# Projection biases on TensorE, key rotation from PSUM, three query masks on ScalarE, loads laid out on the host

### What is the reference?

```python
xn = _layernorm(x, axis=-1)
x = x + attn(xn) + ffn(xn)
# attn: 16 heads of 8, biases bq, bk, bv, bo, and rotary turning of q and k
q = proj(wq, bq); k = proj(wk, bk); v = proj(wv, bv)
q = q * cos + rotate_half(q) * sin
k = k * cos + rotate_half(k) * sin
attn = softmax(q @ k.T / sqrt(8)); out = (attn @ v) @ wo.T + bo
# ffn: 8 heads of 128, each with 8 experts; top 2 of sigmoid(x @ sel.T) give gate_v and gate_o
v = einsum('bshep,bshe->bhsp', xv, gate_v)
att = softmax(q @ k.T * SCALE)
out = einsum('bshep,hepd->bsd', ctx * gate_o, o_w)
```

### Which lines change?

The bias row lands in partition 0 of a zeroed `b_in_s`, and a second matmul with `one_row` (ones in row 0 only) adds it into the same PSUM bank. VectorE multiplies by cosines and sines straight from PSUM. GpSimd no longer multiplies by cosines nor adds the value bias; its blanks of `qs` and `ks` cover only unused columns, and those of `v_st` come after normalisation. The masks of groups 1 to 3 go to ScalarE, where one instruction covers three groups. Inputs are laid out on the host so that each partition reads one run; `w_in`, the joined cosine and sine table and the bias row are loaded from ScalarE's queue, and rank, route scale and `bo` come as one table.

```diff
@@ loads (sync)
-            sp.dma_start(x_all[:, ts, :], x.rearrange("(t p) d -> p t d", p=P)[:, ts, :]).then_inc(x_loaded[k], 16)
-        sp.dma_start(w_in_s[:, :], w_in).then_inc(w_loaded, 16)
-        sp.dma_start(b_in_s[:, :], b_in...broadcast_to([P, 3 * P])).then_inc(tables_loaded, 16)
-        sp.dma_start(cos_s[:, :, :], ...)   # then sin_s, rank_s, bo_s, rs_b, each a load of its own
+            sp.dma_start(x_all[:, ts, :], x.rearrange("p (t d) -> p t d", d=D)[:, ts, :]).then_inc(x_loaded[k], 16)
+        sp.dma_start(rest_s[:, :], rest_in).then_inc(tables_loaded, 16)
+        sp.dma_start(wqk_s[:, :, :], wqk.rearrange("p (h n) -> p h n", h=H2)).then_inc(wqk_loaded, 16)
...
@@ GpSimd
-        pool.memset(qs[:, :, :, :], 0.0)
-        link(pool.memset(ks[:, :, :, :], 0.0))
+        pool.memset(b_in_s[:, :], 0.0).then_inc(blanks_made, 1)
+        link(pool.memset(one_row[:, :], 0.0))
+        pool.memset(one_row[0:1, :], 1.0).then_inc(bias_put, 1)
+        pool.memset(qs[:, :, :, 0:1], 0.0)
+        pool.memset(qs[:, :, :, USED:SLOT], 0.0)
+        pool.memset(ks[:, :, :, USED:SLOT], 0.0)
         pool.memset(ks[:, :, :, 0:1], -1.0).then_inc(blanks_made, 1)
-        link(pool.memset(v_st[:, :, :, :], 0.0))
...
+        pool.wait_ge(xn_made, 2)
+        pool.memset(v_st[:, :, :, HD1 + 1:SLOT], 0.0)
+        pool.memset(v_st[:, :, :, HD1:HD1 + 1], 1.0)
+        pool.wait_ge(q_spread, GH)
         pool.wait_ge(wqk_loaded, 16)
...
-        for c in range(2):   # cosines of the keys
-            pool.tensor_tensor(turn_a[...], tok[...KEY...], table(cos_s, ts), ALU.mult).then_inc(k_cos_made, 1)
-        pool.tensor_tensor(v_st[:, :, :, 0:HD1], tok[...VAL...], bias, ALU.add).then_inc(v_stack_made, 1)
-        for g in range(1, NG):
-            spread(g)
+        pool.tensor_copy(v_st[:, :, :, 0:HD1], tok[...VAL...]).then_inc(v_stack_made, 1)
+        # acc = x + bo comes here now, after wait_ge(tables_loaded, 32)
@@ ScalarE
+        act.dma_start(w_in_s[:, :], w_in).then_inc(w_loaded, 16)
+        act.dma_start(turns_s[:, :, :, :], ...).then_inc(turns_loaded, 16)
+        act.wait_ge(blanks_made, 1)
+        act.dma_start(b_in_s[0:1, :], b_in.rearrange("(a n) -> a n", a=1)).then_inc(w_loaded, 16)
...
+        def spread(j):
+            act.activation(q_t[:, 1:NG, j, :], q_turned[:, 1:NG, :], ACT.Copy, scale=head_mask[:, j:j + 1]).then_inc(q_spread_act, 1)
...
         for k in range(2):
             move_keys(0, k)
+        act.wait_ge(mask_made, 1)
+        act.wait_ge(st_freed, ST_AT["queries"] + 1)
+        for j in range(GH):
+            spread(j)
@@ TensorE
-            pe.wait_ge(w_loaded, 16)
+            pe.wait_ge(w_loaded, 32)
+            pe.wait_ge(bias_put, 1)
...
-                        ins = pe.matmul(bank[:, at:at + end - begin], xt[...], w_in_s[:, begin:end], start=True, stop=True)
+                        biased = min(end, VAL + P) - begin
+                        pe.matmul(bank[:, at:at + end - begin], xt[...], w_in_s[:, begin:end], start=True, stop=False)
+                        ins = pe.matmul(bank[:, at:at + biased], one_row[:, :], b_in_s[:, begin:begin + biased], start=False,
+                                        stop=True)
@@ VectorE
-        dve.wait_ge(tables_loaded, TABLES)
+        dve.wait_ge(turns_loaded, 16)
...
+        def turn(source, by_cos, by_sin, tiles):
+            dve.tensor_tensor(by_cos, source, table(cos_s, tiles, 0, HD1), ALU.mult)
+            dve.tensor_tensor(by_sin[:, :, :, 0:hf], source[:, :, :, hf:HD1], table(sin_s, tiles, 0, hf), ALU.mult)
+            return dve.tensor_tensor(by_sin[:, :, :, hf:HD1], source[:, :, :, 0:hf], table(sin_s, tiles, hf, HD1), ALU.mult)
...
-        bias_keys(2)
-        turn_sines(0)
-        bias_keys(4)
-        add_cosines(0)
-        bias_keys(6)
+        turn_keys(0)
+        turn_keys(2)
+        add_turned(0)
         # the low parts of the queries
-        turn_sines(1)
-        add_cosines(1)
+        turn_keys(4)
+        turn_keys(6)
+        add_turned(1)
```

More of the change, by code:

```diff
@@ L27 @@
 SLOT = 32
+USED = 1 + 3 * HD1
 GH = P // SLOT
@@ L165, in wait, with build @@
         eng.wait_ge(sem, value)
-def build(nc, x, w_in, wo_t, b_in, bo, rs, cos, sin, rank, wqk, wv, wo, out):
+TURN_COLS = 2 * NT * HD1
+REST_COLS = 1 + E2 + P
+def build(nc, x, w_in, wo_t, b_in, turns, rest_in, wqk, wv, wo, out):
     ctx = ExitStack()
@@ L187, in build @@
     head_mask = sb(common, "head_mask", [P, GH])
-    rs_b = sb(common, "rs_b", [P, 1])
-    bo_s = sb(common, "bo_s", [P, P])
+    rest_s = sb(common, "rest_s", [P, REST_COLS])
+    rs_b, rank_s, bo_s = rest_s[:, 0:1], rest_s[:, 1:1 + E2], rest_s[:, 1 + E2:]
     wo1_s = sb(common, "wo1_s", [P, P])
@@ L213, in build @@
     w_in_s = sb(front, "w_in_s", [P, W_IN])
-    b_in_s = sb(front, "b_in_s", [P, 3 * P])
-    cos_s, sin_s = sb(front, "cos_s", [P, NT, HD1]), sb(front, "sin_s", [P, NT, HD1])
+    b_in_s, one_row = sb(front, "b_in_s", [P, 3 * P]), sb(front, "one_row", [P, P])
+    turns_s = sb(front, "turns_s", [P, 2, NT, HD1])
+    cos_s, sin_s = turns_s[:, 0, :, :], turns_s[:, 1, :, :]
     stats, mv = sb(front, "stats", [P, NT, 6]), sb(front, "mv", [P, NT, 2])
     rstd, newton = sb(front, "rstd", [P, NT]), sb(front, "newton", [P, NT])
-    front_bytes = 4 * (2 * NT * D + NT * W_IN + NT * P + (NT + NQ) * NH1 * SLOT + NG * QS + W_IN + 3 * P
+    front_bytes = 4 * (2 * NT * D + NT * W_IN + NT * P + (NT + NQ) * NH1 * SLOT + NG * QS + W_IN + 4 * P
                        + 2 * NT * HD1 + NT * 10)
@@ L240, in build @@
     v_st = sb(first, "v_st", [P, NT, NH1, SLOT])
-    rank_s = sb(first, "rank_s", [P, E2])
     first.close()
@@ L266, in build @@
     x_loaded = [sem(f"x_loaded{k}") for k in range(2)]
-    w_loaded, tables_loaded, wqk_loaded = sem("w_loaded"), sem("tables_loaded"), sem("wqk_loaded")
+    w_loaded, turns_loaded, tables_loaded, wqk_loaded = (sem("w_loaded"), sem("turns_loaded"), sem("tables_loaded"),
+                                                         sem("wqk_loaded"))
     rv_loaded, ro_loaded, stored = sem("rv_loaded"), sem("ro_loaded"), sem("stored")
@@ L272, in build @@
     x_hi_made, q_rotated, q_hi_made, q_lo_made = sem("x_hi_made"), sem("q_rotated"), sem("q_hi_made"), sem("q_lo_made")
-    k_biased, k_rotated, k_hi_made, k_lo_made = sem("k_biased"), sem("k_rotated"), sem("k_hi_made"), sem("k_lo_made")
-    k_cos_made, v_stack_made = sem("k_cos_made"), sem("v_stack_made")
-    q_spread, q_spread_pool = sem("q_spread"), sem("q_spread_pool")
+    k_read, k_rotated, k_hi_made, k_lo_made = sem("k_read"), sem("k_rotated"), sem("k_hi_made"), sem("k_lo_made")
+    v_stack_made, bias_put = sem("v_stack_made"), sem("bias_put")
+    q_spread, q_spread_act = sem("q_spread"), sem("q_spread_act")
     ex_made, sparse_made = sem("ex_made"), sem("sparse_made")
@@ L287, in build @@
     block = ctx.enter_context(nc.Block())
-    TABLES = 16 * 7
     @block.sync
@@ L317, in _ @@
         sp.wait_ge(d_freed, len(D_AT))
-        sp.dma_start(out.rearrange("(t p) d -> p t d", p=P), acc[:, :, :]).then_inc(stored, 16)
+        sp.dma_start(out.rearrange("p (t d) -> p t d", d=D), acc[:, :, :]).then_inc(stored, 16)
         sp.wait_ge(stored, 16)
@@ L334, in _ @@
                            pattern=[[-1, P]], channel_multiplier=1).then_inc(ident_made, 1)
-        pool.memset(qs[:, :, :, :], 0.0)
-        link(pool.memset(ks[:, :, :, :], 0.0))
+        pool.memset(b_in_s[:, :], 0.0).then_inc(blanks_made, 1)
[4 more added lines that the diff above has]
+        pool.memset(ks[:, :, :, USED:SLOT], 0.0)
         pool.memset(ks[:, :, :, 0:1], -1.0).then_inc(blanks_made, 1)
-        link(pool.memset(v_st[:, :, :, :], 0.0))
-        pool.memset(v_st[:, :, :, HD1:HD1 + 1], 1.0)
         pool.memset(m_pad[:, :, :], 0.0)
         pool.memset(max_pad[:, :, :, :, :], 0.0).then_inc(blanks_made, 1)
[L343 to L349, removed]
+        pool.wait_ge(xn_made, 2)
+        pool.memset(v_st[:, :, :, HD1 + 1:SLOT], 0.0)
+        pool.memset(v_st[:, :, :, HD1:HD1 + 1], 1.0)
+        pool.wait_ge(q_spread, GH)
         pool.wait_ge(wqk_loaded, 16)
@@ L355, in _ @@
         pool.tensor_tensor(k_centred[:, :, :], k_w, k_w[:, :, 0:1].broadcast_to([P, H2, P]), ALU.subtract).then_inc(centred, 1)
-        for c in range(2):
[L359 to L363, removed]
-        pool.wait_ge(st_freed, ST_AT["in", NT - 2] + 1)
[L367 to L379, removed]
-        for g in range(1, NG):
-            spread(g)
+        pool.wait_ge(st_freed, ST_AT["in", NT - 2] + 1)
+        pool.tensor_copy(v_st[:, :, :, 0:HD1], tok[:, :, VAL:VAL + P].rearrange("p t (h e) -> p t h e",
+                                                                                e=HD1)).then_inc(v_stack_made, 1)
+        pool.wait_ge(tables_loaded, 32)
+        pool.tensor_tensor(acc[:, :, :], x_all[:, 0:NQ, :],
+                           bo_s[:, :].rearrange("p (a d) -> p a d", a=1).broadcast_to([P, NQ, D]), ALU.add).then_inc(xo_made, 1)
```

(65 more changed lines are left out.)

### Where does the old version spend its time?

One profiled execution on the slowest core, in us unless ns is written; L12 is line 12 of the kernel. 1 busy time (PEld: TensorE's weight loads), 2 busy tenths in 40 slices (PEclk: granted clock), 3 DMA queues, 4 the chain that ended last, 5 costly groups with the idle time before them and its releaser, 6 DMA issues.

```text
span 298.9 us, 4503 instructions; the slowest of 8 cores (294.1 to 298.9 us)
## 1 busy us (share of the span) xinstructions
PE 271.7 (91%) x1508; PEld 211.0 (71%) x1508; DVE 233.9 (78%) x620; ACT 156.5 (52%) x382; POOL 170.9 (57%) x114
## 2 busy tenths in 40 slices
PE   7478289799999999999999999999999999999943
PEld 7368177555566556677888888888888888888832
DVE  4859958799985743676798798788888888888685
ACT  1024257688788687374573563563653653463400
POOL 8436902703062055239859759759759758568900
PEclk9787859799999999999999999999999999999997
DMA  5630000000200011030220121012021002002000
GB/s 133 156 80 1 0 2 0 2 0 1 72 0 2 0 32 40 1 110 33 70 73 30 41 73 67 4 70 72 0 73 70 0 0 73 1 0 72 0 0 18
DMA packets 7638, 11.03 MB, mean 37 GB/s; under 512 B 2752, under 2 KB 5440, under 8 KB 7616
## 3 DMA queue, kind: packets, MB, share of 16 engines
q1 hardware_dynamic: 7616, 10.75, 11.6%
HBM read 10.62 MB, written 0.13 MB: 36 GB/s over the span
## 4 chain that ended last, share of the span: by engine, by line
PE 79%; DVE 9%; ACT 3%; SPq 3%; DMA 3%; issue 2%; DVEq 0%; ACTq 0%
PE psum L755 15%; PE psum L757 15%; PE psum L756 15%; PE psum L858 8%; PE psum L921 7%; PE psum L906 6%; PE psum L770 5%; DMA wo_s<-in_wo_t 3%; PE psum L819 3%; DVE acc L1138 2%; ACT q_t L567 2%; PE psum L709 2%; SPq L299 1%; DVE max_pad L1113 1%; DVE tok L1026 1%
## 5 line engine op out<-in xcount | busy, mean ns | idle before, releaser
L581 ACT ACTIVATE prod<-psum,gates 128x128 f32<-128x128 f32 x192 | 54.7, 370 | 52.0 <-PE psum L757 52.0
L1138 DVE SCALAR_TENSOR_TENSOR v_f<-psum,gates,v_f 128x128 f32<-128x128 f32 x256 | 69.6, 342 | 6.6 <-PE psum L757 6.6
L755 PE MATMUL psum<-wv_hi,x_hi 128*128 128x512 f32 x128 | 56.9, 445 | 1.1 <-ACT q_t L567 1.1
L757 PE MATMUL psum<-wv_lo,x_hi 128*128 128x512 f32 x128 | 50.5, 394 | 0.0
L756 PE MATMUL psum<-wv_hi,x_lo 128*128 128x512 f32 x128 | 50.4, 393 | 0.0
L1113 DVE TENSOR_REDUCE max_pad<-psum 128x1 f32<-128x1024 f32 x32 | 38.6, 1217 | 9.7 <-PE psum L770 9.4
L617 ACT ACTIVATE prob<-psum 128x512 f32<-128x512 f32 x64 | 34.6, 597 | 15.3 <-PE psum L921 15.0
L391 POOL TENSOR_TENSOR wv_lo<-raw_v,wv_hi 128x1024 fp32r<-128x1024 f32 x8 | 19.2, 2398 | 39.0 <-ACT wv_hi L547 29.6
L1136 DVE TENSOR_SCALAR v_f<-psum,gates 128x128 f32<-128x128 f32 x64 | 19.5, 347 | 26.1 <-PE psum L757 26.0
L421 POOL TENSOR_TENSOR part<-prod 128x768 f32<-128x768 f32 x16 | 29.5, 1843 | 11.8 <-ACT prod L581 11.8
L1138 DVE SCALAR_TENSOR_TENSOR acc<-psum,go,acc 128x128 f32<-128x128 f32 x128 | 34.6, 343 | 1.9 <-PE psum L757 1.9
(11 more groups left out here) (147 smaller groups left out, 511.1 us busy)
## 6 DMA issues: line engine op xcount, KB each, us to landing
raw_v<-in_wv SPq DMA_DIRECT2D x8, 512.0 KB, 3.3
raw_o<-in_wo SPq DMA_DIRECT2D x8, 512.0 KB, 3.2
wqk_s<-in_wqk SPq DMA_DIRECT2D x1, 1024.0 KB, 10.3
x_all<-in_x SPq DMA_DIRECT2D x2, 256.0 KB, 3.3
w_in_s<-in_w_in SPq DMA_DIRECT2D x1, 256.0 KB, 5.2
b_in_s<-in_b_in SPq DMA_DIRECT2D x1, 192.0 KB, 5.5
out<-acc SPq DMA_DIRECT2D x1, 128.0 KB, 2.1
bo_s<-in_bo SPq DMA_DIRECT2D x1, 64.0 KB, 7.1
```

The costliest lines, as they stand in the source:

```text
L581: ins = act.activation(prod[:, t, e, :], bank[:, e * P:(e + 1) * P], ACT.Copy, scale=gates[:, col:col + 1])
L755: pe.matmul(bank, l_hi, r_hi, start=True, stop=False)
L757: return pe.matmul(bank, l_hi, r_lo, start=False, stop=True)
L1138: ins = dve.scalar_tensor_tensor(out=outs[side], in0=src, scalar=g, in1=outs[side], op0=ALU.mult, op1=ALU.add)
```

### What were the times without the change?

| | before |
|---|---|
| median of 3 runs | 303.44 us (302.06 to 305.89) |
| profiled execution, its own time | 300.64 us |
| profiled execution, span of the slowest core | 298.9 us |
| spans of the 8 cores | 294.1 to 298.9 us |
| busy: TensorE | 271.7 us (91%) |
| busy: VectorE | 233.9 us (78%) |
| busy: GpSimd | 170.9 us (57%) |
| busy: ScalarE | 156.5 us (52%) |

### Did it help?

Change in run time: -3.4%.

| | before | after |
|---|---|---|
| median, four runs each on one chip | 302.75 us (300.03 to 305.89) | 291.0 us (290.56 to 293.53) |
| ratio, 95% interval | | 0.9661 [0.9581, 0.9742] |
| spans of the 8 cores (profiled execution) | 294.1 to 298.9 us | 285.4 to 289.0 us |
| busy: TensorE, VectorE | 271.7, 233.9 us | 269.4, 218.4 us |
| busy: ScalarE, GpSimd | 156.5, 170.9 us | 159.0, 156.2 us |

The kernel is faster by 3.4%, some 10 us. The ratio leaves out executions in which a die ran at a lower granted clock, so it gives less than the 11.75 us between the medians. The forecast was 291.5 us.

The account below looks back on a forecast made before the run. TensorE is busy from about 52 us on, so the start of the first score products (39.46 us) counts. Rotation 11 us earlier, splits some 3 more, masks 1 to 2 back: net 12, 303.4 to 291.5 us, range 287 to 297.

Parts of the forecast that it names:

- Normalised tokens come about 4 us earlier: Normalisation on VectorE: without the long memset beside it, tokens are ready about 4 us earlier, 2.7 from the Newton step.
- Without the idle gap TensorE projects at the faster rate: Projections after TensorE's warm-up: 640 columns in 1.33 us (2.1 ns each) instead of 1,664 in 5.02 us (3.0 ns).
- Rotation from 13 us to 22 us, first score product 14 us earlier: First rotation near 13 us instead of 19.3, last key rotation ends near 22 instead of 33.0: 11 us; splits some 3 more.
- Bias products, 4.8 us: Biases on TensorE during projection: 2,304 added columns cost about 4.8 us, nearly half before the first bank is full.
- The key splits, 4.68 us to 1.4: Two key splits on VectorE, stretched to 4.68 us beside GpSimd's masks, take an estimated 1.4 us for both when left alone.
- Masks on ScalarE give back 1 to 2 us: Four mask copies, about 0.8 us each, ahead of exponentials and key evictions make TensorE wait, costing 1 to 2 us.

### Why was the prediction right in its sum, and where a step failed?

The main cause of the outcome is that GpSimd's elementwise work no longer stands in VectorE's way in the front stage. With the blanks, weight centring and masks of GpSimd put back as they were, and everything else of the change kept, the kernel took 298.1 us, 0.9923 of before, against 0.9661 with the whole change: about 8 of the 10 us (5 to 11 by the intervals). With only the masks of groups 1 to 3 back on GpSimd and the weight centring early again, 3 us of it were given up (293.78 us). The other way round, the kernel before with the GpSimd part alone took 289.2 us by the median of those cores that ran at a clock of 0.97 to 0.98, against 297.4 before; its other cores ran at a lower clock, so this weighs less.

The traces show the mechanism as waits that end with the GpSimd instruction: a step on 4 elements a partition takes 3.73 us beside a blank and 0.17 alone. TensorE lost with it: with the GpSimd part put back, it stood idle 7.23 us ahead of its first work on the tokens and its granted clock from 10 to 20 us was 0.55, against 3.09 us and 0.83. How the 8 us divide between VectorE's waits and TensorE's clock was not taken apart. The Trainium skill, "SBUF — State Buffer", section "Who interferes with whom", says that a VectorE instruction with two SBUF inputs contends with a GpSimd instruction that reads SBUF, one in a two-port mode with any, and one with at most one SBUF input outside those modes with none. The traces agree: products from PSUM kept their 0.27 to 0.43 us beside GpSimd kept busy by extra subtractions, a product of two SBUF tiles took 0.16 us beside a blank and 1.82 us beside a subtraction, and an operation with a scalar waited for a blank, as above; its wait is in the rows, its mode in none.

The rest of the change, with its early tables, biases on TensorE and rotation from PSUM, was worth 0.8% when the GpSimd part was undone; it carried the loss from late tokens in the same figure.

Point by point:

- **The forecast was 291.5 us in a range of 287 to 297; measured were 291.0.** The ratio, 0.9661, stands for some 10 us where the sum had 12. That the time came out so close is partly luck: the sum had no loss from late tokens, which took 3.4 us, and against it the bias products cost 1.3 us less than forecast and the 1 to 2 us for the masks did not show. Without the late tokens the gain is 4.5%, some 13.6 us, more than the forecast.
- **"Normalised tokens come about 4 us earlier" failed.** The saving itself was there: from the landing of the tokens to the first turn on TensorE it took 8.0 us before (3.65 to 11.61) and 4.0 after (6.73 to 10.68). But the landing was taken as unchanged, and on the slowest core it came 3 us later, because the weights and tables were now loaded at once with the tokens from a second queue. There the first turn came 0.9 us earlier, not 4. The tokens landed at 4.27 to 6.73 us over the cores, against 3.55 to 4.31 before. With those loads put behind the tokens on one queue they landed by 4.11 us and the kernel took 287.59 us, 3.4 us less. This is what the Trainium skill, "DMA: Bandwidth & Descriptors", section "Issuing engines are not separate DMA queues", leads to expect: transfers of all issuing engines run on the same 16 DMA engines and interleave. The landing times agree.
- **"Without the idle gap TensorE projects at the faster rate" failed with it on four cores, the slowest among them, and held on the other four.** On the slowest core TensorE stood idle 3.09 us after its warm-up and its granted clock from 10 to 20 us was a mean of 0.83 of 2.4 GHz (0.66 before, 0.5 being the lower level, 1.2 GHz). On the four cores where its first turn came by 8.45 us that clock was 1.00, on the four where it came at 9.23 us or later 0.83 to 0.84; the length of the gap alone does not part them (0.80 to 1.83 us and 1.77 to 3.09). With the tokens first, the gap on the slowest core was 1.24 us and the clock 1.00. Late tokens thus cost twice: from landing to the first score product the changed kernel needs 22.1 us on the cores where they land early and 23.3 to 23.7 where they land after 5 us.
- **Rotation from 13 us to 22 us, first score product 14 us earlier.** The changed kernel starts rotating at 16.7 us, ends at 25.7 and has the first score product 9.4 us earlier (slowest core). With the tokens first these are 12.6, 21.6 and 13.5 us: the steps behind the failed one held. The wait for the tables until 19.3 us is gone; VectorE's first rotation now waits for TensorE.
- **Bias products, 4.8 us.** Right in kind, a little too large: without them the kernel took 3.5 us less. Of their 2,304 columns 768 lie ahead of the first full bank, a third and not nearly half. They lie on the chain; whether the adds on VectorE that they replace would cost more in this order was not tried.
- **The key splits, 4.68 us to 1.4.** Measured 0.69 each.
- **Masks on ScalarE give back 1 to 2 us.** TensorE does wait 1.66 us for the key eviction behind them. It doesn't show in the sum: from the first score product to the first beat it took 15.2 us before and 15.0 after. The clock granted to TensorE in that stretch was higher (0.99 from 30 to 45 us, against 0.84 from 40 to 55 before), which may have covered it; how much it covered is not shown.
- **A wait that I had not seen cost nothing.** VectorE stands 2.82 us until ScalarE, which works in order, has rounded the queries; the last projected bank was full only at 24.1 us, and the last rotation began at 24.12.

### What carries over to other kernels?

Before moving work off a busy engine, look for instructions on it that take several times the time of their twins: where such an instruction ends together with one of GpSimd, the cheap cure is to move or shrink that GpSimd work, and to give VectorE one input from PSUM. Loads that are moved to a second queue to be early are early at the expense of the load that the first computation waits for, so put that one alone in front. And when a sum comes out right, check the terms: here a loss of 3.4 us hid inside a forecast that was 0.5 us off.

### What did the runs show that I had not expected?

- Three loads of 256, 64 and 1.5 KB issued at once with the tokens from another queue delayed the first 256 KB by up to 3 us, and by different amounts on the cores (4.27 to 6.73 us), which spread the spans from 285.4 to 289.0 us. In line behind the tokens, the spread was 284.6 to 285.4 us.
- A held-up VectorE instruction waits only for the GpSimd instruction that runs, even if the next one follows at once: with five subtractions back to back (2.0 us each), the four that were hit on the slowest core lost 0.1, 0.1, 0.6 and 1.3 us and then went through.
